# Graph attention on one core: the order of TensorE's products and weighted sums in the second layer

**Profiler page.** How to read it: one execution, slowest core, us unless ns; L and a number is a source line. 1 busy time by engine, 2 the same in 40 slices (tenths; PEclk the granted TensorE clock), 3 DMA queues, 4 the chain that set the end, 5 groups by cost and what they waited for, 6 DMA issues and landing times. The chain is left out here.

```text
span 1865.2 us, 19898 instructions
## 1 busy us (share of the span) xinstructions
PE 1510.0 (81%) x6700; PEld 612.1 (33%) x6700; DVE 1435.1 (77%) x1659; ACT 1222.3 (66%) x1424; POOL 214.8 (12%) x112
## 2 busy tenths in 40 slices
PE   6998877876678886588888888848977679999996
PEld 4664323332232223222222222225532133333333
DVE  5235379999749999799999999966756757788874
ACT  6665666664469996499999999952128724444432
POOL 0000058877200000000000000020001100000000
PEclk9999989999889998799999999976989979999998
DMA  9105422222222220345454445413446335555541
GB/s 342 46 1 205 181 68 72 66 69 74 75 82 90 91 91 23 137 149 171 173 173 166 151 171 171 147 49 139 164 164 203 102 112 170 160 170 169 170 133 46
DMA packets 84668, 239.24 MB, mean 128 GB/s; under 512 B 10627, under 2 KB 16910, under 8 KB 80718
## 3 DMA queue, kind: packets, MB, share of 16 engines
q1 hardware_dynamic: 84566, 237.96, 38.2%
HBM read 201.03 MB, written 36.90 MB: 128 GB/s over the span
## 5 line engine op out<-in xcount | busy, mean ns | idle before, releaser
L2390 ACT ACTIVATE l_U<-l_ps,l_e 128x1024 f32<-128x1024 f32 x96 | 106.8, 1113 | 136.9 <-PE l_ps L2290 136.9
L2301 PE MATMUL l_acc<-l_W,l_hW 128*128 128x512 f32 x384 | 186.0, 607 | 12.5 <-DVE l_W L2441 6.0
L1519 ACT ACTIVATE l_ps<-l_X,l_ad,l_per_head 128x1024 f32<-128x1024 f32 x160 | 192.3, 1203 | 4.7 <-DVE l_X L1555 4.7
L1308 ACT ACTIVATE l_t<-l_masked,l_ad 128x1024 bf16<-128x1024 f32 x180 | 181.1, 1259 | 0.0
L1530 ACT ACTIVATE l_E<-l_ps 128x1024 f32<-128x1024 f32 x160 | 163.3, 1021 | 14.2 <-PE l_ps L1474 13.0
L979 DVE TENSOR_TENSOR_SCAN l_hs<-l_dA,l_state,l_dBu 128x512 f32<-128x512 f32 x128 | 156.8, 1266 | 16.4 <-POOL l_dBu L719 7.5
L2441 DVE TENSOR_TENSOR l_W<-l_U,adjT 128x1024 f32<-128x1024 f32 x96 | 117.4, 1223 | 60.6 <-ACT l_U L2390 60.1
L719 POOL TENSOR_TENSOR l_dBu<-adjT,l_bc 128x1024 f32<-128x1024 f32 x64 | 150.5, 2358 | 53.1 <-DVE l_hs L979 38.3
L1485 PE MATMUL l_acc<-l_E,l_V 128*32 128x512 f32 x1024 | 136.4, 604 | 23.4 <-DVE l_sums L1569 9.9
L1474 PE MATMUL l_ps<-l_BT,ident_b 128*128 128x512 bf16 x512 | 152.9, 380 | 0.0
L1471 PE MATMUL l_ps<-l_rows,ident_b 128*128 128x512 bf16 x320 | 97.7, 387 | 48.5 <-ACT l_ps L1519 37.4
(11 more groups left out here) (370 smaller groups left out, 2665.0 us busy)
## 6 DMA issues: line engine op xcount, KB each, us to landing
l_BT<-adj_masks SPq DMA_DIRECT2D x128, 512.0 KB, 3.3
l_mk<-l_masks SPq DMA_DIRECT2D x96, 512.0 KB, 3.6
adjT<-in_adjT SPq DMA_DIRECT2D x16, 1024.0 KB, 5.7
l_bc<-l_b_rows SPq DMA_DIRECT2D x64, 256.0 KB, 3.2
l_masks<-l_mk SPq DMA_DIRECT2D x32, 512.0 KB, 3.7
adj_bf<-l_adj_b SPq DMA_DIRECT2D x32, 256.0 KB, 2.0
adj_masks<-l_mask SPq DMA_DIRECT2D x16, 512.0 KB, 2.9
l_BT<-l_masks SPq DMA_DIRECT2D x16, 512.0 KB, 4.0
```

Source lines behind the costliest of these rows:

```text
L1308: act.activation(out, masked[:, h % 2, half, :, :].rearrange("p q c -> p (q c)"), ACT.Identity, bias=ad[:, jb, h:h + 1]).then_inc(s_t, 1)
L1519: act.activation(ps[:, g % PR, :, :].rearrange("p q c -> p (q c)"), X[:, g % XR, :], ACT.Prelu, bias=ad[:, jb, h:h + 1], scale=of_heads["e ...
L2301: mm = pe.matmul(acc[:, q, :], hW[:, jb, :], W[:, g % 2, ds(q * CH, CH)], start=jb == 0, stop=jb == NB - 1, skip_group_check=True)
```

**Starting point.**

| | before |
|---|---|
| time, median of 3 runs | 1869.15 us (1867.75 to 1869.92) |
| the profiled execution | 1867.01 us, span 1865.2 us |
| the attention's units, from the span's start | about 770 to 1230 us |
| TensorE busy, whole span | 1510.0 us (81%) |
| VectorE busy, whole span | 1435.1 us (77%) |
| ScalarE busy, whole span | 1222.3 us (66%) |

**Reference program.**

```python
n = x.shape[0]
h = (x @ W.T).reshape(n, H, D)
a_src = jnp.einsum('nhd,hd->nh', h, attn_src)
a_dst = jnp.einsum('nhd,hd->nh', h, attn_dst)
attn = a_src[:, None, :] + a_dst[None, :, :]
attn = attn + adj_matrix[:, :, None] * edge_W[:, 0] + edge_b
mask = (adj_matrix > 0)[:, :, None]
attn = jnp.where(mask, attn, -jnp.inf)
attn = jnp.where(attn >= 0, attn, ALPHA * attn)
attn = jax.nn.softmax(attn, axis=1)
h_out = jnp.einsum('ijh,jhd->ihd', attn, h).reshape(n, H * D)
```

**Patch.** TensorE's loop issues the row and mask products of unit g + 2, no longer g + 1, before the weighted sum that ends with unit g. Buffers, waits and the loops of the other engines stay.

```diff
                 shift(0)
+                shift(1)
                 for g in range(NU):
-                    if g + 1 < NU:
-                        shift(g + 1)
+                    if g + 2 < NU:
+                        shift(g + 2)
                     if g % 2:
                         weigh(g // 2)
                     if g % UNITS == 8 and g > UNITS:
```

**Forecast.** ScalarE was taken to bound the second layer's attention, busy 443.40 of 460 us. 31 delays of 0.90 us make 28 us, less 1 us or so of small waits: 1869.15 + 27 = 1896 us, range 1887 to 1902.

**Effect.** The edit cost 1.9% of the run time.

The changed kernel takes 1903.98 us (median of 4 runs, 1901.00 to 1906.59), the kernel before 1868.49 us in the same comparison (1867.75 to 1869.92): 35.5 us more, a ratio of 1.019 (95% interval 1.0176 to 1.0205). The forecast was 1896 us, with a range of 1887 to 1902.

A forecast was written before the change was run, and what follows sets the result against it.

The forecast's parts named there:

- ScalarE sets the pace and has no slack: Second layer's attention: ScalarE is busy 443.40 of 460 us, so a delay to its exponentials is not recovered.
- The place: Exponential 9 must wait for the weighted sum of units 6 and 7: one loss per eight units, 31 over 256 units.
- The three other odd units: Units 5 and 7 have early leakys on VectorE; after leaky 3 ScalarE has about 2.2 us of work against 1.99 needed.
- The price of one delay: Exponential 9 starts 0.90 us later, near 1017.54, after a sum ending at 1017.50; 31 x 0.90 = 28 us.
- None recovered: Over the attention, none of the 28 us of delays is won back, as ScalarE has no slack.
- 1 us or so: Small waits elsewhere in the attention may go, 1 us or so in all.
- 13.0 us of ScalarE's waits for products: Idle ahead of the exponentials waiting for a mask product: 13.0 of 14.2 us, all that earlier products can win.
- its rival: The sum's wait stays hidden and the 13.0 us of product waits goes: 1856 us; chance of faster 0.05.

**Why the prediction had the direction right and the size wrong.**

A unit of the second layer's attention goes from VectorE's logits to a leaky activation (on ScalarE, or for three units of eight on VectorE), TensorE's row and mask products, ScalarE's exponential into one of three E buffers, and after every second unit TensorE's weighted sum of two E buffers. The pattern repeats every eight units, called an eight here. The forecast was 1896 us, 1902 at most; the changed kernel took 1903.98 us.

The main cause: in the changed kernel the weighted sum of units 6 and 7 of each eight stands on TensorE behind the products of unit 9, which first need unit 9's leaky activation on ScalarE; and the exponential of unit 9 overwrites the E buffer of unit 6, so it must wait for that sum. ScalarE, which sets the pace, then stands still for 1.27 us, 31 times, 39.5 us in all. In the kernel before, moving only that one place ahead lengthened the attention by 33.7 us (the whole change: by 35.0); in the changed kernel, putting only that place back left it 1.5 us longer than before; and a fourth E buffer, with the changed order everywhere, shortened it by 31.5 us against the same kernel with three (both with one head's row in the logits of all heads). The Trainium skill, in Perfetto Trace Analysis under Optimization Strategy, says that the same gap repeating on the engine that should be saturated can mean too few buffers for the next tile. The trace agrees: the gap is 1.27 or 1.28 us each time, and one more buffer removed it.

Point by point:

- ScalarE sets the pace and has no slack: right. Its busy time stayed (443.40 and 442.01 us), and the stage grew by its waits.
- The place: right. It was said to be one per eight units, 31 in all, ahead of exponential 9, because unit 10's leaky runs on VectorE and leaves ScalarE with one exponential to do.
- The three other odd units were said to have room: right in the cost, and at one of them by luck. Putting the sum first at the one place alone brought the loss to nothing. But exponential 11 came 3.41 us after leaky 11 (1036.39 to 1039.80), as late as exponential 9 after leaky 9 and held by the sum in the same way, where it had come after 3.35 us before (1017.56 to 1020.91). The 0.06 us cost nothing only because exponential 12 was waiting for its own products anyway, 2.33 us after leaky 12 (2.34 before). Units 13 and 15 ran short, by 0.18 and 0.31 us, only where a head's sums were turned back late.
- The price of one delay: this is the step that failed, a term that was mis-sized. It was put at 0.90 us, from 0.88 us between the start of the products and TensorE's next work and 0.04 us from the end of the sum to the exponential. Measured: 0.97 us (products at 1033.30, sum at 1034.27), 1.07 us for the sum, and then 0.12 us (sum over at 1035.34, exponential at 1035.46). That makes 3.41 instead of 2.33 us after leaky 9: 1.08 us. The 0.88 had been read from products followed by a transpose; a sum comes 0.09 us later behind products than a transpose does (0.52 against 0.43 us from the mask product's start), and the 0.04 from an exponential that a mask product releases, not a sum. Over 31 eights the 0.18 us make 5.6 us.
- "None recovered" with "1 us or so" of small waits: the rest of each eight became 0.08 us shorter (15.29 - 3.41 = 11.88 against 14.29 - 2.33 = 11.96 us), 2.5 us in 31 eights. Most of it is exponential 7, which came 1.20 us after leaky 8 before (1012.00 to 1013.20), held by products that stood behind a weighted sum, and 1.13 or 1.14 us after it in the changed kernel where no turning back is late.
- The turning back of a head's sums (a transpose on TensorE, once per head) was left out of the forecast's sum, which put it at nothing. The change also moves it behind the products of unit 10, VectorE waits for it up to 2.11 us, and its next leaky activations are late. Seven eights took 15.84 instead of 15.29 us: 3.9 us. With the turning back issued one unit earlier the stage shrank by 3.6 us.

The sum again, from measured terms: 31 x 1.08 - 31 x 0.08 + 7 x 0.55 = 34.9 us, against 35.0 us measured. The forecast had 28 - 1 = 27. Of the 8 us that it missed, 5.6 are the price of the delay and 3.9 the turning back, less the 1.5 us more that the rest of the eights gave back.

The prediction also took 13.0 us of ScalarE's waits for products as what an earlier product can win, and its rival, that the sum's wait stays hidden and these 13.0 us go, rested on that. This price was wrong too. About 2.5 us of it stand ahead of the stage's first two exponentials (2.07 and 0.42 us). The rest are waits of at most 0.19 us between two exponentials in a row, and TensorE's order does not set them: exponential 9 came 2.33 us after leaky 9 (1014.31 to 1016.64), and unit 9's products had started 0.05 us after that leaky's end (1015.51 to 1015.56), so there was nothing to issue earlier. With the fourth E buffer and TensorE two units ahead everywhere exponential 9 still came 2.34 us after its leaky, with the same 0.19 us of waiting. The kernel with two units ahead at all places but one took 1865.79 us against 1870.57 for the kernel before, no measurable gain.

**What to carry to other kernels.**

When an in-order engine issues work earlier, look at what is now issued later on that engine, and at which buffers that later work holds: moving the producers ahead by one unit can need one more buffer downstream of them, as E did here. Look too at whether the earlier work can start earlier at all: here unit 9's products were issued ahead, but their own input came no sooner. The place where it hurts is found by walking through a full cycle of the pattern (here eight units), since one unit with less work on the pacing engine is enough. Small things that ride along in the same loop, such as a transpose once per head, move too and need their own line in the sum.

**What the runs showed of the hardware.**

A weighted sum (128x32 tiles, four side by side) starts 0.52 us after the start of the last pair of full-width products ahead of it (1033.75 to 1034.27), a full-width transpose 0.43 us after (1035.71 to 1036.14), and TensorE's next products start 1.00 us after the start of a sum that itself takes 1.07. The Trainium skill, in TensorEngine Tiling (Array Packing) under Key Properties, says that changing the tiling mode drains TensorE. The trace agrees as far as it goes, with 0.09 us into the sum. The sum differs from the products in its type as well, but the transpose that follows without that gap is f32 too; no run here separates the two.

An exponential that a weighted sum releases starts 0.12 us after the sum's end in the trace (1035.34 to 1035.46), one that a mask product releases 0.04 us after the product's (1016.60 to 1016.64 in the kernel before). The ends of TensorE's instructions are modelled in the profile, so the starts are the firmer figures: 1.19 us from the sum's start, 0.63 from the mask product's.

Activations of ScalarE overlap in the trace: a leaky of 1.20 us is followed by an exponential 1.13 us after its start where nothing holds it (1021.10 to 1022.23 in the changed kernel). So a wait can hide where no idle time is shown: exponential 7 came 1.20 us after such a leaky in the kernel before, with no idle time ahead of it, because its products ended only at 1013.16, 0.04 us before it started.
